# A four-layer convolution kernel: turning the third image and its mask by DMA instead of on TensorE

## The chip, the cores and the metric

The kernel runs on one core of one Trainium2 chip. The metric is the device time of one execution in microseconds (us); the median of three runs of the kernel before is 6415.52 us.

## What is computed

The input holds 8192 images of 8 channels, 16 by 16, in f32. Four layers follow each other, each a residual on a group-normalised input (`_gn`, four groups of two channels). Cut to what matters here:

```python
x = x + _L0_conv_ref(_gn(x), ...)   # tensor-train matrix, 2048 x 2048
x = x + _L1_conv_ref(_gn(x), ...)   # 3x3 convolution, batch norm over all images, relu
x = x + _L2_conv_ref(_gn(x))        # blur, twice, below
x = x + _L3_conv_ref(_gn(x), ...)   # 3x3 convolution, batch norm over all images, relu

mask = jnp.clip(x, 0.0, 1.0)        # _L2_conv_ref
for _ in range(2):
    filtered = blur(mask)
    local_var = jnp.maximum(blur(mask * mask) - filtered * filtered, 0.0)
    edge_weight = jnp.exp(-local_var * 10.0)
    mask = edge_weight * filtered + (1.0 - edge_weight) * mask
return (mask > 0.5).astype(x.dtype)
```

The two batch norms need sums over all images, so the work is cut into three passes over the data.

## The kernel before

A tile is 128 images, one a partition, 2048 values each; there are 64 tiles, and each pass loops over all of them. Pass 1 does layer 0 and the convolution of layer 1. The middle pass (`pass_2`) finishes layer 1, does the blur layer and the convolution of layer 3. Pass 3 finishes layer 3. Between passes the statistics are gathered.

The blur and the convolution need the image with its pixels on the partitions, so data is turned. The blur works on the normalised image x2 (`xhat`), clipped (`mask`). Its result, a mask of zeros and ones (`over`, f16, pixels on partitions), is turned back to rows of images and added to x2, which gives the third image `x3`. `x3` is normalised (`x3hat`), turned again, and split into a high and a low f16 part (`x3T_hi`, `x3T_lo`, high = the f16 rounding, low = the rest), from which TensorE computes the convolution in three products.

In `pass_2` every engine runs a function `slot(t)` for each t, with its instructions in an order written out by hand and with semaphores between engines. A slot works on several tiles at once: the blur of tile t (`unit`, eight of them: two iterations, two halves of the channels, two output halves; a unit is two blurs, of the mask in bank `f` and of its square in bank `q`), the third image of tile t-1, the convolution of tile t-2 (`conv`, four parts n, each into one PSUM bank of `ps`), and the loads for later tiles. The order of TensorE (PE) in a slot is: units (0,0,0) and (0,0,1); conv 0 and 1; turning `over` of t-1; units (0,1,0), (0,1,1); turning `xhat` of t+1; units (1,0,0), (1,0,1); conv 2 and 3; turning `x3hat` of t-1; units (1,1,0), (1,1,1).

Around the convolution, ScalarE (ACT) copies each part to `y3` (`copy_y3`, L1022), VectorE (DVE) takes statistics of `y3` (L1176) and only then goes on with the differences of unit (1,0,1) (L1108, L1114), whose weights ACT computes (L996) just before it makes the high parts (L1081). DVE subtracts the low parts (`x3_low`, L1125). All DMAs are issued by SyncE (SP) on one queue, in program order.

A unit on PE cannot write its bank before DVE has read the one before (`need(pe, diff_done, ...)`), which holds PE to within two units of DVE:

```python
need(pe, diff_done, t.times(8, u - 1))
...
need(pe, var_done, t.times(8, u - 1))
```

Pass 1 already turns its images by DMA transposes. For the second image its steps are: ACT rounds to f16 (L599), GpSimd (POOL) subtracts (L523), SP issues two DMA transposes of 128 x 2048 f16 (L478). For the first image the same is done in quarters (L610, L518, L470).

## Time and profile before

| | |
|---|---|
| median of 3 runs | 6415.52 us (6413.06 to 6416.44) |
| profiled execution | 6415.08 us, span 6413.3 us |
| pass 1 ends | about 3272 us |
| middle pass | about 3320 to 5897 us |
| pass 3 | from about 5928 us |
| busy, whole span | PE 89%, DVE 54%, ACT 41%, POOL 32% |

Times in the views are microseconds from the start of the span. A timeline row gives start, duration, engine, source line and operation, out<-in, and the number of merged instructions; in brackets stands how long the engine had been idle before it and who ended that. Durations in such rows are occupancy, and consecutive instructions overlap a little: the distance between starts is the pace. Names leave out the pass and buffer numbers: `p_b` and `p_a` are the four banks of `ps`, `p_x_hi` in pass 1 is a high part in rows. A row of stretches gives the stretch and its length, the busy time and instructions of PE, PEld (weight loads), DVE, ACT and POOL, the granted TensorE clock as a share of 2.4 GHz, the DMA share and GB/s.

### The profile page before, as it was taken

To read this page: it belongs to the slowest core of one execution; us is meant where nothing else is said; L and a number is where in the kernel's file an instruction comes from. 1 tells how busy PE (TensorE), PEld (TensorE's weight loads), DVE (VectorE), ACT (ScalarE), POOL (GpSimd) and SP (SyncE) were. 2 spreads that over 40 slices of the span, in tenths; PEclk is the share of its full clock that TensorE was granted. 3 is DMA by queue.
4 is the path that set the end of the run, shared out by engine and by line. 5 is a ranking of instruction groups with operands and counts; after the bars stand their busy time and mean duration, and the time that the engine had idled before them with its cause. 6 is when DMAs were issued, how large, how long until landed. Compare 5 with 4: busy or idle time off the path is not lost. (4 is left out here: it accounts for less than half of the span.)

```text
span 6413.3 us, 85204 instructions
## 1 busy us (share of the span) xinstructions
PE 5739.4 (89%) x28328; PEld 3036.1 (47%) x28328; DVE 3475.8 (54%) x6477; ACT 2651.7 (41%) x4163; POOL 2027.6 (32%) x2127
## 2 busy tenths in 40 slices
PE   7999999999999999999949999999999999997000
PEld 4454445444544445444525555555555555554000
DVE  5333333333333333333338888888888888886333
ACT  3111111111111111111127777777777777763777
POOL 2333333333433333333313333333333333331000
PEclk9999999999999999999979999999999999998555
DMA  2444434443443344434432333223333333321999
GB/s 55 100 111 120 100 99 108 119 104 99 106 119 106 99 104 118 109 100 103 112 109 93 112 107 111 106 106 106 106 106 106 106 109 110 110 86 70 420 425 405
DMA packets 662433, 817.47 MB, mean 127 GB/s; under 512 B 575496, under 2 KB 579848, under 8 KB 580104
## 3 DMA queue, kind: packets, MB, share of 16 engines
q1 hardware_dynamic: 662160, 813.78, 40.6%
q8 instruction: 177, 2.90, 0.2%
q14 instruction: 96, 0.79, 0.0%
HBM read 340.74 MB, written 338.69 MB: 106 GB/s over the span
## 5 line engine op out<-in xcount | busy, mean ns | idle before, releaser
L566 PE MATMUL p_tt<-tt_hi,p_xT_hi 128*128 128x512 f16 x4096 | 1553.1, 379 | 24.4 <-DMA p_xT_lo<-p_x_lo 19.6
L566 PE MATMUL p_tt<-tt_lo,p_xT_hi 128*128 128x512 f16 x4096 | 1552.9, 379 | 0.0
L566 PE MATMUL p_tt<-tt_hi,p_xT_lo 128*128 128x512 f16 x4096 | 1552.9, 379 | 0.0
L655 DVE SCALAR_TENSOR_TENSOR p_x<-p_tt,p_x 128x512 f32<-128x512 f32 x256 | 177.0, 692 | 1520.7 <-PE p_tt L566 1520.7
L895 PE MATMUL p_f<-p_mask,p_blur 128*128 128x512 f32 x2048 | 966.6, 594 | 0.9 <-ACT p_fsq L989 0.9
L901 PE MATMUL p_q<-p_sq,p_blur 128*128 128x512 f32 x2048 | 962.5, 592 | 1.0 <-ACT p_sq L1005 1.0
L599 ACT ACTIVATE p_x_hi<-p_hat 128x512 f16<-128x512 f32 x256 | 161.1, 629 | 1938.2 <-DVE p_hat L673 1927.2
L857 POOL TENSOR_TENSOR p_mask<-p_mask,p_step 128x512 f32<-128x512 f32 x256 | 326.8, 1277 | 1352.0 <-DVE p_step L1121 1350.2
L566 PEld LDWEIGHTS p_tt<-tt_hi,p_xT_hi 128*128 128x128 f16 x4096 | 400.9, 98 | 506.8 <-DMA p_xT_lo<-p_x_lo 19.9
L566 PEld LDWEIGHTS p_tt<-tt_hi,p_xT_lo 128*128 128x128 f16 x4096 | 400.9, 98 | 483.7 <-issue 0.7
L566 PEld LDWEIGHTS p_tt<-tt_lo,p_xT_hi 128*128 128x128 f16 x4096 | 400.9, 98 | 475.0 <-issue 0.6
L901 PEld LDWEIGHTS p_q<-p_sq,p_blur 128*128 128x128 f32 x2048 | 389.0, 190 | 491.1 <-issue 472.6
L528 POOL TENSOR_TENSOR p_x_var<-p_x_mv,p_eps 128x1 f32<-128x1 f32 x256 | 106.0, 414 | 1529.2 <-DVE p_x_mv L662 1529.2
L895 PEld LDWEIGHTS p_f<-p_mask,p_blur 128*128 128x128 f32 x2048 | 374.7, 190 | 400.4 <-issue 398.6
L610 ACT ACTIVATE p_x_hi<-p_hat 128x512 f16<-128x512 f32 x256 | 147.1, 621 | 702.7 <-DVE p_hat L646 702.7
L1121 DVE SCALAR_TENSOR_TENSOR p_step<-p_weight,p_step 128x512 f32<-128x512 f32 x512 | 339.5, 683 | 179.9 <-ACT p_weight L996 179.3
L989 ACT ACTIVATE p_fsq<-p_f 128x512 f32<-128x512 f32 x512 | 304.0, 594 | 310.2 <-PE p_f L895 310.2
L1243 ACT ACTIVATE p_relu<-p_y,offset,factor 128x256 f32<-128x256 f32 x512 | 370.2, 806 | 143.7 <-DMA p_y<-y_rows 143.7
L1016 ACT ACTIVATE p_relu<-p_y,offset,factor 128x256 f32<-128x256 f32 x512 | 391.7, 828 | 60.3 <-DMA p_y<-y_rows 55.4
L585 PE MATMUL p_cv<-conv_hi,p_x1T_hi 128*128 128x256 f16 (+2 forms) x1408 | 376.0, 279 | 19.2 <-ACT p_y L619 12.3
L585 PE MATMUL p_cv<-conv_lo,p_x1T_hi 128*128 128x256 f16 (+2 forms) x1408 | 385.2, 278 | 0.0
L585 PE MATMUL p_cv<-conv_hi,p_x1T_lo 128*128 128x256 f16 (+2 forms) x1408 | 375.2, 278 | 0.0
(119 smaller groups left out, 8946.1 us busy)
## 6 DMA issues: line engine op xcount, KB each, us to landing
x_rows<-p_x SPq DMA_DIRECT2D x128, 1024.0 KB, 6.2
y_rows<-p_y SPq DMA_DIRECT2D x128, 1024.0 KB, 4.1
p_y<-y_rows SPq DMA_DIRECT2D x128, 1024.0 KB, 7.0
p_x<-x_rows SPq DMA_DIRECT2D x128, 1024.0 KB, 7.4
p_x<-in_x_dram SPq DMA_DIRECT2D x64, 1024.0 KB, 8.5
out_dram<-p_relu SPq DMA_DIRECT2D x64, 1024.0 KB, 9.1
p_xT_hi<-p_x_hi SPq DMA_TRANSPOSE x256, 2.4
p_xT_lo<-p_x_lo SPq DMA_TRANSPOSE x256, 2.5
```

The costliest lines, as they stand in the source:

```text
L566: last = nc.tensor.matmul(tt_ps[n % 2][:], a[:, k, :], group(b[:, k, :], n), start=(k == 0 and i == 0), stop=(k == BLOCKS - 1 and i == 2))
L585: last = nc.tensor.matmul(cv_ps[n % 2][:, o:o + P * (j1 - j0)], a[:, w_in, :], b[:, P * j0:P * j1], start=(i == 0 and v == 0), stop=(i == ...
L599: act.activation(part_of(x1_hi, g), hat[:, (g + 1) % 2, :].rearrange("p (w k) -> p w k", w=W), ACT.Copy).then_inc(x1_hi_done, 1)
L610: act.activation(group(x_hi, g), hat[:, g % 2, :], ACT.Copy).then_inc(x_hi_done, 1)
L655: dve.scalar_tensor_tensor(group(x1[:], g).rearrange("p (n k) -> p n k", k=W), tt_ps[g % 2][:].rearrange("p (k n) -> p n k", k=W), 1.0 / T ...
L857: pool.tensor_tensor(m, m, step[:, u, :], ALU.add).then_inc(mask_done, 1)
L895: last = nc.tensor.matmul(f_ps[o][:], blur[:, h, P * o:P * o + P], flat(part(mask, t.place(2), cg, h)), start=(h == 0), stop=(h == 1))
L901: last = nc.tensor.matmul(q_ps[o][:], blur[:, h, P * o:P * o + P], flat(part(sq, it, cg, h)), start=(h == 0), stop=(h == 1))
L989: act.activation(fsq[:, u % 4, :], f_ps[o][:], ACT.Square).then_inc(fsq_done, 1)
L1016: return act.activation(relu[:, HW * c:HW * c + HW].rearrange("b (h w) -> b h w", w=W), ys[:, t.place(2), :, H * c:H * c + H].rearrange("b ...
L1121: dve.scalar_tensor_tensor(step[:, u, :], weight[:, u % 4, :], 1.0, step[:, u, :], ALU.min, ALU.mult).then_inc(step_done, 1)
L1243: last = act.activation(relu[:, t.place(4), HW * c:HW * c + HW].rearrange("b (h w) -> b h w", w=W), ys[:, t.place(4), :, H * c:H * c + H]. ...
```

## The change

`over` and the split `x3` are turned by DMA transposes issued by SP; TensorE no longer turns them. `over` goes to a new buffer `over_rows` (two transposes of 128 x 1024 f16 a tile), from which DVE adds. `x3hat` is now written in the order of the convolution's rows (its reading of `x3` then steps 16 elements), ACT makes the high part and GpSimd the low part in rows, and two transposes of 128 x 2048 f16 a tile bring them to `x3T_hi` and `x3T_lo`. DVE's `x3_low` goes. The weights overwrite `var`, the banks of `ps` are used in their natural order, and some waits of the banks are on other events. The core of the diff:

```diff
-        x3hat = sb("p2_x3hat", [P, FEAT])
+        x3hat = sb("p2_x3hat", [P, W, CH])
...
-        weight = sb("p2_weight", [P, 4, UNIT])
...
+        over_rows = sb("p2_over_rows", [P, C, 2, P], F16)
+        x3_hi, x3_lo = sb("p2_x3_hi", [P, W, CH], F16), sb("p2_x3_lo", [P, W, CH], F16)
...
-        ps = ps[2:] + ps[:2]
-        rows_ps = [bank[:].bitcast(F16) for bank in ps[2:]]
...
+                    sp.wait_ge(over_done, t.times(2))
+                    sp.sem_inc(turn_clear, 1)
+                    need(sp, x3_done, t.times(2, -2))
+                    sp.sem_inc(turn_clear, 1)
+                    for o in range(2):
+                        sp.dma_start_transpose(out=over_rows[:, :, o, :], in_=flat(over[:, o])).then_inc(over_in, 16)
                     sp.wait_ge(x3_done, t.times(2))
                 if exists(f, tiles):
                     sp.dma_start(xs[:, f.place(4)], x1_d[f.times(1)]).then_inc(x_in[f.place(4)], 16)
                 if exists(t - 1, tiles):
                     sp.dma_start(x3_d[t.times(1, -1)], x3[:]).then_inc(x3_stored, 16)
+                    sp.wait_ge(x3_lo_done, t.times(4))
+                    sp.sem_inc(turn_clear, 1)
+                    need(sp, conv_done, t.times(4, -4))
+                    sp.sem_inc(turn_clear, 1)
+                    for out, rows in ((x3T_hi, x3_hi), (x3T_lo, x3_lo)):
+                        sp.dma_start_transpose(out=out[:], in_=rows[:].rearrange("p w k -> p (w k)")).then_inc(x3T_in, 16)
                 if exists(t - 2, tiles):
                     sp.wait_ge(y3_done, t.times(4, -4))
                     sp.dma_start(y3_d[t.times(1, -2)], y3[:].rearrange("p w k -> p (w k)")).then_inc(y3_stored, 16)
...
+            def low_x3(t, g):
+                pool.wait_ge(x3_hi_done, t.times(4, g + 1))
+                need(pool, x3T_in, t.times(32))
+                pool.tensor_tensor(part_of(x3_lo, g), part_of(x3hat, g), part_of(x3_hi, g), ALU.subtract).then_inc(x3_lo_done, 1)
...
+                if prv:
+                    for k in range(GROUPS):
+                        low_x3(t - 1, k)
...
-                if n >= 2 and exists(t + 1, tiles):
-                    pe.wait_ge(mask_in, t.times(4, n + 5))
-                elif n >= 2 and exists(t - 1, tiles):
-                    pe.wait_ge(x3_done, t.times(2, n - 3))
-
+                if n >= 2 and exists(t + 3, tiles):
+                    pe.wait_ge(mask_in, t.times(4, n + 13))
+                elif n < 2 and exists(t + 2, tiles):
+                    pe.wait_ge(mask_in, t.times(4, n + 9))
+                elif exists(t - 1, tiles):
+                    pe.wait_ge(y3_done, t.times(4, n - 3))
+                if n == 0:
+                    pe.wait_ge(x3T_in, t.times(32, 32))
                 steps = list(conv_steps(n))
                 for i, (w_in, j0, j1) in enumerate(steps):
-                    if w_in % 4 == 0 or i == 0:
-                        pe.wait_ge(x3_lo_done, t.times(4, max(n, w_in // 4) - 7))
                     at = P * (w_in - 1 + j0 - 4 * n)
...
-                    conv(t, 0)
-                    conv(t, 1)
-                if prv:
-
-                    for j in range(2):
-                        if old:
-                            pe.wait_ge(x3_lo_done, t.times(4, j - 5))
-
-                        pe.wait_ge(over_done, t.times(2, j - 1))
-                        for k in range(8):
-                            last = nc.tensor.transpose(rows_ps[j][:, P * k:P * k + P], over[:, k % 2, CG * j + k // 2, :], ident16)
-                        last.then_inc(tr_over, 1)
+                    conv(t - 2, 0)
+                    conv(t - 2, 1)
...
-                        if j >= 2 and prv:
-                            pe.wait_ge(x3_done, t.times(2, j - 3))
-                        elif old:
+                        if old and j < 2:
                             pe.wait_ge(y3_done, t.times(4, j - 7))
+                        elif exists(t - 3, tiles):
+                            pe.wait_ge(y3_done, t.times(4, j - 11))
                         else:
                             need(pe, mask_in, t.times(4, j + 1))
...
-                    conv(t, 2)
-                    conv(t, 3)
-                if prv:
-
-                    pe.wait_ge(x3hat_done, t.times(1))
-                    for j in range(4):
-                        if old and (j >= 2 or not nxt):
-                            pe.wait_ge(y3_done, t.times(4, j - 7))
-                        elif nxt:
-                            pe.wait_ge(mask_in, t.times(4, j + 5))
-
-                        for k in range(4):
-                            last = nc.tensor.transpose(ps[j][:, P * k:P * k + P], blocks_of(x3hat[:])[:, :, 4 * j + k], ident)
-                        last.then_inc(tr_x3, 1)
...
-                act.activation(weight[:, u % 4, :], var[:, u % 4, :], ACT.Exp, scale=-10.0).then_inc(weight_done, 1)
+                act.activation(var[:, u % 4, :], var[:, u % 4, :], ACT.Exp, scale=-10.0).then_inc(weight_done, 1)
...
+            def normalise(t):
+                need(act, tr_mask, t.times(4))
+                act.wait_ge(rooted[0], t.times(1, 1))
                 for g in range(GROUPS):
-                    last = act.activation(group(out, g), group(source, g), ACT.Identity, bias=shift[i][:, g:g + 1],
-                                          scale=rstd[i][:, g:g + 1])
-                last.then_inc(done, 1)
+                    last = act.activation(group(xhat[:], g), group(xs[:, t.place(4)], g), ACT.Identity, bias=shift[0][:, g:g + 1],
+                                          scale=rstd[0][:, g:g + 1])
+                last.then_inc(xhat_done, 1)
+
+            def normalise_x3(t):
+                need(act, x3_lo_done, t.times(4))
+                act.wait_ge(rooted[1], t.times(1, 1))
+                for g in range(GROUPS):
+                    act.activation(part_of(x3hat, g), group(x3[:], g).rearrange("p (k w) -> p w k", w=W), ACT.Identity,
+                                   bias=shift[1][:, g:g + 1], scale=rstd[1][:, g:g + 1]).then_inc(x3hat_done, 1)
+
+            def high_x3(t):
+                need(act, x3T_in, t.times(32))
+                need(act, x3_lo_done, t.times(4))
+                for g in range(GROUPS):
+                    act.wait_ge(x3hat_done, t.times(4, g + 1))
+                    act.activation(part_of(x3_hi, g), part_of(x3hat, g), ACT.Copy).then_inc(x3_hi_done, 1)
...
-                    for j in range(4):
-                        act.wait_ge(tr_x3, t.times(4, j - 3))
-                        act.activation(x3T_hi[:, 4 * j:4 * j + 4, :], ps[j][:].rearrange("p (k b) -> p k b", k=4),
-                                       ACT.Copy).then_inc(x3_hi_done, 1)
+                    high_x3(t - 1)
...
-            def x3_low(t, j):
-                dve.wait_ge(x3_hi_done, t.times(4, j + 1))
-                dve.tensor_tensor(x3T_lo[:, 4 * j:4 * j + 4, :], ps[j][:].rearrange("p (k b) -> p k b", k=4),
-                                  x3T_hi[:, 4 * j:4 * j + 4, :], ALU.subtract).then_inc(x3_lo_done, 1)
...
-                need(dve, tr_over, t.times(2, cg - 1))
+                need(dve, over_in, t.times(32))
...
+                    need(dve, x3hat_done, t.times(4, -4))
+                    dve.wait_ge(over_in, t.times(32))
                     for j in range(2):
-                        dve.wait_ge(tr_over, t.times(2, j - 1))
-                        dve.tensor_tensor(x3[:, 1024 * j:1024 * j + 1024], rows_ps[j],
-                                          xs[:, (t - 1).place(4), 1024 * j:1024 * j + 1024], ALU.add).then_inc(x3_done, 1)
+                        at = slice(FEAT // 2 * j, FEAT // 2 * j + FEAT // 2)
+                        dve.tensor_tensor(x3[:, at], over_rows[:].rearrange("p c o b -> p (c o b)")[:, at],
+                                          xs[:, (t - 1).place(4), at], ALU.add).then_inc(x3_done, 1)
...
-                if prv:
-                    for j in range(4):
-                        x3_low(t - 1, j)
```

On TensorE, at the end of the convolution in a slot (names in brackets are the semaphores waited for), the kernel before has the turning of `x3hat` between the last product and the unit (1,1,0):

```order
L918 MATMUL p_a<-conv_hi,p_x3T_lo 128x256
L967 REGISTER_ALU
L972 REGISTER_ALU [waits p2_x3hat_done]
L975 MATMUL p_b<-ident,p_x3hat 128x128 [waits p2_mask_in]
L975 MATMUL p_b<-ident,p_x3hat 128x128 x3
L972 REGISTER_ALU
L975 MATMUL p_b<-ident,p_x3hat 128x128 [waits p2_mask_in]
L975 MATMUL p_b<-ident,p_x3hat 128x128 x3
L975 MATMUL p_a<-ident,p_x3hat 128x128 [waits p2_y3_done]
L975 MATMUL p_a<-ident,p_x3hat 128x128 x3
```

After the change the unit follows the last product directly (lines are those of the changed file):

```order
L943 MATMUL p_b<-conv_hi,p_x3T_lo 128x256
L73 REGISTER_ALU
L919 MATMUL p_f<-p_mask,p_blur 128x512 [waits p2_mask,p2_diff,p2_fsq]
L919 MATMUL p_f<-p_mask,p_blur 128x512
L925 MATMUL p_q<-p_sq,p_blur 128x512 [waits p2_sq1,p2_var]
```

The turning has gone, so the last convolution part and unit (1,1,0) are neighbours. Four units later, in the next slot, the first convolution part comes after the changed kernel's new wait:

```order
L925 MATMUL p_q<-p_sq,p_blur 128x512
L934 REGISTER_ALU
L938 REGISTER_ALU [waits p2_mask_in]
L943 MATMUL p_a<-conv_hi,p_x3T_hi 128x256 [waits p2_x3T_in]
L943 MATMUL p_a<-conv_lo,p_x3T_hi 128x256
```

It waits for `p2_x3T_in`, the landing of both transposes, where the kernel before waited part by part for DVE (`p2_x3_lo`).

On SyncE, one slot of the kernel before is this (`y_rows` and `x_rows` are the DRAM arrays):

```order
L814 DMA p_y<-y_rows 128x2048
L816 REGISTER_ALU
L818 DMA p_x<-x_rows 128x2048 [waits p2_x3_done]
L820 ISA
L820 DMA x_rows<-p_x 128x2048
L822 REGISTER_ALU
L823 DMA y_rows<-p_y 128x2048 [waits p2_y3_done]
L825 ISA [waits p2_y3_stats]
L825 DMA y_stats<-p_y_st 128x48
```

And this is the same slot after the change:

```order
L818 DMA p_y<-y_rows 128x2048
L820 REGISTER_ALU
L825 DMA_TRANSPOSE p_over_rows<-p_over 128x8x128 [waits p2_over,p2_x3_done]
L825 DMA_TRANSPOSE p_over_rows<-p_over 128x8x128
L828 DMA p_x<-x_rows 128x2048 [waits p2_x3_done]
L830 ISA
L830 DMA x_rows<-p_x 128x2048
L831 REGISTER_ALU
L836 DMA_TRANSPOSE p_x3T_hi<-p_x_hi 128x16x128 [waits p2_x3_lo,p2_conv]
L836 DMA_TRANSPOSE p_x3T_lo<-p_x_lo 128x16x128
L839 DMA y_rows<-p_y 128x2048 [waits p2_y3_done]
L841 ISA [waits p2_y3_stats]
```

The store of `y3` now stands behind the transposes of `x3`, and the transposes of `over` stand behind that store, the statistics and the load of the next `y`.

## Rows read from the trace of the kernel before

**Rows 1.** Busy time of each engine, 600 us of the middle pass.

```profile
4000.00:4600.00 600.00, 600.00 (x2700) 336.39 (x2699) 491.60 (x946) 428.60 (x673) 192.17 (x211) 1.00 0.31 109
```

**Rows 2.** Timeline of TensorE, one slot of the middle pass.

```profile
4001.47 1.88 PE L895 MATMUL p_f<-p_mask,p_blur 128*128 128x512 f32 x4
...
4015.21 0.27 PE L918 MATMUL p_b<-conv_hi,p_x3T_hi 128*128 128x256 f16 x1
...
4018.97 1.06 PE L939 MATMUL p_a<-ident,p_over 128*128 128x128 f16 x16
4019.86 1.94 PE L895 MATMUL p_f<-p_mask,p_blur 128*128 128x512 f32 x4
...
4039.16 1.06 PE L975 MATMUL p_b<-ident,p_x3hat 128*128 128x128 f32 x8
...
4040.97 1.88 PE L895 MATMUL p_f<-p_mask,p_blur 128*128 128x512 f32 x4
```

**Rows 3.** Timeline of ScalarE, behind the end of the convolution.

```profile
4043.38 1.18 ACT L996 ACTIVATE p_weight<-p_var 128x512 f32<-128x512 f32 x2
4044.46 1.06 ACT L1081 ACTIVATE p_x3T_hi<-p_b 128x512 f16<-128x512 f32 x2
```

**Rows 4.** Timeline of VectorE, the same slot.

```profile
4020.93 2.35 DVE L1149 TENSOR_TENSOR p_x<-p_a,p_x 128x1024 f32<-128x1024 f16 x2
...
4035.39 0.68 DVE L1114 SCALAR_TENSOR_TENSOR p_var<-p_q,p_fsq 128x512 f32<-128x512 f32 x1
4040.00 2.71 DVE L1176 BATCH_NORM_STATS2 p_y_st<-p_y 128x6 f32<-128x256 f32 x8 [3.92 <-ACT p_y L1022]
...
4043.21 0.68 DVE L1114 SCALAR_TENSOR_TENSOR p_var<-p_q,p_fsq 128x512 f32<-128x512 f32 x1
```

**Rows 5.** Timeline of pass 1, its first tile: rounding, subtraction, transpose.

```profile
87.50 1.15 ACT L610 ACTIVATE p_x_hi<-p_hat 128x512 f16<-128x512 f32 x2 [13.09 <-DVE p_hat L646]
88.20 2.26 POOL L518 TENSOR_TENSOR p_x_lo<-p_hat,p_x_hi 128x512 f16<-128x512 f32 x2 [1.32 <-ACT p_x_hi L610]
...
89.53 1.33 SPq L470 DMA_TRANSPOSE p_xT_hi<-p_x_hi  x1
```

**Rows 6.** Timelines of SP and PE, pass 1's last transposes, queue empty.

```profile
3251.75 1.89 SPq L478 DMA_TRANSPOSE p_x1T_hi<-p_x_hi  x1
3253.68 2.57 SPq L478 DMA_TRANSPOSE p_x1T_lo<-p_x_lo  x1
3256.30 0.87 SPq L492 DMA_DIRECT2D y_rows<-p_y  x1
3258.54 0.39 PE L585 MATMUL p_cv<-conv_hi,p_x1T_hi 128*128 128x256 f16 x1 [6.89 <-DMA p_x1T_lo<-p_x_lo]
```

**Rows 7.** The same stretch by microsecond: engines, clock and DMA.

```profile
3256.00:3257.00 1.00, 0.00 (x0) 0.00 (x0) 0.00 (x0) 0.00 (x0) 0.00 (x0) 0.97 1.16 214
...
3258.00:3259.00 1.00, 0.46 (x3) 0.33 (x4) 0.00 (x0) 0.00 (x0) 0.00 (x0) 0.50 0.95 401
...
3263.00:3264.00 1.00, 1.00 (x5) 0.54 (x4) 0.00 (x0) 0.00 (x0) 0.00 (x0) 0.62 0.00 0
```

**Rows 8.** Timeline of SP in pass 1, transposes behind a store and a load.

```profile
1219.82 0.40 SPq L485 DMA_DIRECT2D x_rows<-p_x  x1
1220.43 0.36 SPq L487 DMA_DIRECT2D p_x<-in_x_dram  x1
1224.30 5.16 SPq L478 DMA_TRANSPOSE p_x1T_hi<-p_x_hi  x1
1229.50 1.91 SPq L478 DMA_TRANSPOSE p_x1T_lo<-p_x_lo  x1
```

**Rows 9.** DMA issues, 1000 to 2000 us: count, median us to landing.

```profile
p_x1T_lo<-p_x_lo SPq DMA_TRANSPOSE x20, 4.4
```

**Rows 10.** ScalarE by form in the middle pass: busy us, mean ns.

```profile
L1016 ACT ACTIVATE p_relu<-p_y,offset,factor 128x256 f32<-128x256 f32 x120 | 92.0, 829 | 0.0
...
L1011 ACT ACTIVATE p_x3hat<-p_x,p_shift,p_rstd 128x512 f32<-128x512 f32 x60 | 43.9, 806 | 0.0
```

More of the change, by code:

```diff
@@ L802, in flat, with part_of @@
             return ap.rearrange("p c b -> p (c b)")
+        def part_of(rows, g):
+            return rows[:, :, CH // GROUPS * g:CH // GROUPS * g + CH // GROUPS]
         @block.sync
@@ L923, in slot @@
             def slot(t):
-                cur, nxt, prv, old = (exists(t + k, tiles) for k in (0, 1, -1, -2))
+                cur, nxt, old = (exists(t + k, tiles) for k in (0, 1, -2))
                 if cur:
@@ L962, in slot @@
                 if old:
[L963 to L976 removed]
+                    conv(t - 2, 2)
+                    conv(t - 2, 3)
                 if cur:
@@ L994, in weigh @@
                 act.wait_ge(var_done, t.times(8, u + 1))
-                need(act, step_done, t.times(8, u - 3))
-                act.activation(weight[:, u % 4, :], var[:, u % 4, :], ACT.Exp, scale=-10.0).then_inc(weight_done, 1)
+                act.activation(var[:, u % 4, :], var[:, u % 4, :], ACT.Exp, scale=-10.0).then_inc(weight_done, 1)
             def square(t, it, cg):
@@ L1031, in slot @@
                 if nxt:
-                    need(act, tr_mask, t.times(4, 4))
-                    normalise(t + 1, 0, xhat[:], xs[:, (t + 1).place(4)], xhat_done)
+                    normalise(t + 1)
                 if cur:
@@ L1061, in slot @@
                 if prv:
-                    need(act, tr_x3, t.times(4, -4))
-                    normalise(t - 1, 1, x3hat[:], x3[:], x3hat_done)
+                    normalise_x3(t - 1)
                 if cur:
@@ L1112, in differences @@
                 dve.wait_ge(q_done, t.times(8, u + 1))
-                need(dve, weight_done, t.times(8, u - 3))
+                need(dve, step_done, t.times(8, u - 3))
                 dve.scalar_tensor_tensor(var[:, u % 4, :], q_ps[o][:], 1.0, fsq[:, u % 4, :], ALU.mult, ALU.subtract).then_inc(var_done, 1)
@@ L1120, in weighted @@
                 dve.wait_ge(diff_done, t.times(8, u + 1))
[L1121 to L1126 removed]
+                dve.scalar_tensor_tensor(step[:, u, :], var[:, u % 4, :], 1.0, step[:, u, :], ALU.min, ALU.mult).then_inc(step_done, 1)
             def threshold(t, cg):
[L1130 removed]
+                need(dve, over_in, t.times(32))
                 for o in range(2):
```

8 lines of the change are left out of this document (3 added, 5 removed).

## The prediction

> **What bounds the kernel now.** I read the busy times of a stretch of the middle pass first [rows 1]: TensorE (PE) is busy for all 600 us of it at full clock, VectorE (DVE) for 82%, ScalarE (ACT) for 71%, GpSimd (POOL) for 32%. So the middle pass runs at the pace of PE. The timeline of PE then gives the slot [rows 2]: unit (1,1,0) starts at 4001.47 and again at 4040.97, so a slot takes 39.50 us. In it the turning of the mask takes 4018.97 to 4019.86, 0.89 us, and the turning of `x3hat` 4039.16 to 4040.97, 1.81 us. The timelines of ACT and DVE [rows 3, 4] show what follows the end of the convolution at 4039.16; pass 1 shows what a rounding, a subtraction on POOL and a pair of transposes cost one after the other [rows 5 to 8].
>
> **What it removes.** PE loses 0.89 + 1.81 = 2.70 us a slot. Were PE still never idle, the slot would be 36.80 us. DVE loses four subtractions, which costs or gives nothing as long as it isn't the bound. The weights' new place and the banks' order change no duration.
>
> **The first new path: end of convolution to the next convolution.** Time 0 is the end of convolution parts 2 and 3. All of what follows stands behind it in ACT's and DVE's own order, as before. DVE starts the statistics of `y3` at 0.84 (4040.00) and ends the variance of unit (1,0,1) at 4.73 (4043.21 + 0.68) [rows 4]; ACT makes its weights and starts the high parts at 5.30 (4044.46) [rows 3]. Before, PE turned `x3hat` in the first 1.81 us of this; now it runs on, so it reaches the next convolution sooner, and this path doesn't shorten.
>
> From there I take pass 1. A low part on POOL starts 0.70 after its high part (87.50, 88.20), which gives 6.00; three more at half of 2.26 give 9.39; the transpose is issued 1.33 after the last low part starts (88.20, 89.53), which gives 10.72 [rows 5]. The pair of 128 x 2048 transposes, issued at 3251.75 on an empty queue, let PE go on at 3258.54, 6.79 later [rows 6]. Nothing should stand in the queue ahead of it, since the load of x and the store of x3 were issued half a slot earlier. So the next convolution can start at 10.72 + 6.79 = 17.51.
>
> PE has only four units to do in that time, 4001.47 to 4015.21 = 13.74 us [rows 2]. It waits 3.8 us. The rest of its slot is 4015.21 to 4039.16 less 0.89, 23.06 us. The slot by this path is 17.51 + 23.06 = 40.57 us, 1.07 more than before. Break-even of this path is a chain shorter by 1.07 us.
>
> A rule of the Trainium skill speaks against this number. The rate that the trace shows for a pair is 214 GB/s [rows 7], so its 1.05 MB take 4.9 us. The Trainium skill, Advanced Engine Details and Errata, section X-Bar Transpose (TRN2), has transposes as fast as regular DMAs, at 350 to 400 GB/s; by it the pair would take about 2 us less, an estimate, and the slot would be some 38.5 us, faster than before. I go by the trace, which has 64 such pairs in pass 1.
>
> **The second new path: the mask's transposes behind the queue.** SP issues in program order. Behind the pair for x3 come the store of y3, at 3256.30 - 3251.75 = 4.55 behind the pair's first issue [rows 6], so at 15.27; then the statistics and the load of the next y; only then the mask's pair, whose mask DVE has ready by then. In pass 1 a store issued at 1219.82, a load at 1220.43 and a pair behind them: its second half is issued at 1229.50 and lands 4.4 later at 1233.9, 14.08 after the store [rows 8, 9]. While the load is in flight the first transpose sits 5.16 us in issue. The mask's pair has half the data, 2.4 us less. So it lands 11.7 behind the store, at 26.95; bounds are 24.5 (2 us sooner if the y load is quicker than the x load of pass 1) and 29 (no saving for half the data).
>
> DVE adds the mask to x2 then, and from this addition to the end of the variance of unit (1,0,0) it is without a pause, 4020.93 to 4035.39 + 0.68 = 15.14 us; the `y3` statistics come next [rows 4]. They start 0.84 behind the end of the convolution. That closes a loop: 26.95 + 15.14 - 0.84 = 41.25 us a slot. PE waits for DVE in it, because a unit can't overwrite a bank before its difference is taken. What waited 3.92 us in front of the statistics before [rows 4] is the slack that this uses up.
>
> **Smaller terms.** ACT's four normalisations of x3 now read with steps of 16 elements. The trace has a step only in `relu`, 829 ns for 256 elements, against 806 ns for 512 in sequence [rows 10]. The cost is between nothing and 4 x 0.85 = 3.4 us; ACT lies beside DVE for most of it, and I take 0.25 us on the path (upper bound 1.7). The rounding from SBUF instead of PSUM and the addition from SBUF I take as before. POOL gets 4.5 us more a slot, from 32% to some 43%, in a stretch where it was idle. At the end of the pass both transfers stand bare once: 4.4 for the mask's pair, 6.79 for the other, the subtractions 1.33 + 3.39, less 2.70 on PE and some 2.4 for DVE's, about 11 us in all.
>
> **The sum.** Slot 41.25 + 0.25 = 41.5 us, 2.0 more than 39.50, in 62 slots that hold both a blur and a convolution: 124 us. With 11 at the end, on the profiled execution's 6415.08 us, which is 0.4 below the median of the runs: 6550 us.
>
> **Rivals.**
> - Only the first path counts, since the mask lands by 26.3: 40.57 us a slot, 62 x 1.07 + 11 = 77 us, 6492. For it: the y load of the middle pass may be quicker. Chance 0.2.
> - The queue is worse, or the stepping costs ACT in full: 42.9 us a slot and up, 62 x 3.4 + 11 = 222 us, 6637. For it: transposes wait for what is ahead, as the 5.16 us show. Chance 0.15.
> - The clock. PE fell idle at 3258.54 - 6.89 = 3251.65; in the microsecond from 3256 the clock still shows 0.97, from 3258 it shows 0.50, and in the one from 3263 it comes back, some 4.9 us after PE resumed [rows 6, 7]. That cost half of the 4.9, 2.4 us. If the wait at each convolution did the same, the slot would be 43.9 and the time 6415 + 62 x 4.4 + 11 = 6699. Against it: a wait of 3.8 us is shorter than the 4.4 to 5.3 after which it fell there. The Trainium skill, TensorE: Matmul & The Clock Gate, section HAM oscillation, describes such a fall in each turn of a loop that waits for a DMA; no row here has it repeated. Chance 0.07.
> - Other side: the transposes move at the rate of plain DMAs, 401 GB/s in the store behind the last pair [rows 7]. The pair is 4.9 - 2.6 = 2.3 us shorter, the mask's 1.1, and the y store starts 2.3 sooner: paths 38.3 and 37.8. At 38.3: -74 + 8 = 6349 us. It decides from the point at which the first chain is under 16.4 us and the mask lands by 25.2. Against it: the rates in pass 1. With all else that could make the chain short, down to PE's bound of 36.8 (62 x -2.7 + 11 = 6259): chance 0.13.
> - It comes out even, both loops at 39.1 to 39.5: chance 0.06.
>
> **How the numbers follow.** The forecast, slots of 40.9 to 42.3, has 0.39 (6513 to 6600). A difference under 0.2%, 13 us, can't be told from none. Faster 0.13, same 0.06, slower 0.81. The range runs from 6400, which leaves out nearly all of the faster cases, to 6650, which leaves out most of the clock's: 0.8 between.
>
> **What would show it.** In the changed profile: PE idle of 3 to 4 us at the first product of convolution 0, released by the DMA to `x3T_lo`; about 6.8 us from the issue of `x3T_hi` to it; the issue of the mask's first transpose stretched well over 2 us by the y load; DVE idle before the addition of the mask by 2 to 4 us; the idling before the `y3` statistics near nothing; slots of 41.5 us; the mean clock still 1.00. I'd be wrong if the transposes of the middle pass land in under 5 us as a pair, if the mask's pair passes the y load, or if PE's clock falls in each slot.

## The result

The changed kernel takes 6837.78 us (median of 4 runs, 6834.99 to 6840.92) against 6415.98 us before (4 runs, 6413.06 to 6418.51): a ratio of 1.0658, interval 1.0639 to 1.0676. It is slower by 422 us. The forecast had the sign, and 134 us of it.

The middle pass holds all of the loss. Its first and last product of `f` (min/median/max ns, first and last start), before and then after:

```profile
L895 PE MATMUL p_f<-p_mask,p_blur x2048: 592/592/917, 3351.9 to 5860.6; 128*128 128x512 f32 x187
```

```profile
L919 PE MATMUL p_f<-p_mask,p_blur x2048: 592/592/1193, 3351.6 to 6257.6; 128*128 128x512 f32 x187
```

From first to last is 2508.7 us before and 2906.0 us after, 397 us more, or 6.3 us in each of 63 slots. The last `y3` statistics start at 5894.9 before (34.3 us behind the last `f`), and after at

```profile
L1184 DVE BATCH_NORM_STATS2 p_y_st<-p_y x512: 405/409/430, 3454.7 to 6315.9; 128x6 f32<-128x256 f32 x171
```

58.3 us behind it, another 24 us. 397 + 24 = 421.

**One slot of the changed kernel.** Busy time, clock and DMA by stretch (the first row answers to [rows 1]):

```profile
4000.00:4600.00 600.00, 518.29 (x1918) 264.52 (x1917) 425.32 (x761) 395.82 (x575) 271.55 (x236) 0.93 0.46 126
...
4024.00:4025.00 1.00, 0.00 (x0) 0.00 (x0) 0.00 (x0) 0.00 (x0) 0.00 (x0) 0.56 1.15 285
4025.00:4030.00 5.00, 4.90 (x23) 3.10 (x24) 0.00 (x0) 0.60 (x1) 0.00 (x0) 0.50 1.00 331
4030.00:4031.00 1.00, 1.00 (x5) 0.46 (x4) 0.00 (x0) 0.00 (x0) 0.00 (x0) 0.52 0.88 314
4031.00:4032.00 1.00, 1.00 (x10) 0.80 (x8) 0.00 (x0) 0.09 (x1) 0.00 (x0) 1.00 1.14 261
```

PE is no longer the bound, and behind its wait the granted clock is at the lower level, 1.2 GHz, until 4031. The timelines of one slot, engine by engine. PE (answers to [rows 2]):

```profile
4004.26 1.88 PE L919 MATMUL p_f<-p_mask,p_blur 128*128 128x512 f32 x4
...
4017.15 1.88 PE L925 MATMUL p_q<-p_sq,p_blur 128*128 128x512 f32 x4
4025.10 0.39 PE L943 MATMUL p_a<-conv_hi,p_x3T_hi 128*128 128x256 f16 x1 [6.07 <-DMA p_x3T_lo<-p_x_lo]
...
4031.72 1.94 PE L919 MATMUL p_f<-p_mask,p_blur 128*128 128x512 f32 x4
...
4071.73 0.40 PE L943 MATMUL p_a<-conv_hi,p_x3T_hi 128*128 128x256 f16 x1 [5.86 <-DMA p_x3T_lo<-p_x_lo]
```

ACT and POOL (answer to [rows 3, 5]):

```profile
4009.55 2.17 ACT L1029 ACTIVATE p_x_hi<-p_x3hat 128x512 f16<-128x512 f32 x4
```

```profile
4010.32 7.51 POOL L885 TENSOR_TENSOR p_x_lo<-p_x3hat,p_x_hi 128x512 f16<-128x512 f32 x4 [3.34 <-ACT p_x_hi L1029]
```

SP, its issues (answer to [rows 6, 8]):

```profile
4018.00 1.96 SPq L836 DMA_TRANSPOSE p_x3T_hi<-p_x_hi  x1
4020.01 3.42 SPq L836 DMA_TRANSPOSE p_x3T_lo<-p_x_lo  x1
4023.54 0.53 SPq L839 DMA_DIRECT2D y_rows<-p_y  x1
...
4025.13 0.64 SPq L818 DMA_DIRECT2D p_y<-y_rows  x1
4026.12 5.54 SPq L825 DMA_TRANSPOSE p_over_rows<-p_over  x2
```

DVE (answers to [rows 4]):

```profile
4005.09 2.71 DVE L1184 BATCH_NORM_STATS2 p_y_st<-p_y 128x6 f32<-128x256 f32 x8 [1.32 <-ACT p_y L1038]
...
4013.70 3.12 DVE L1132 SCALAR_TENSOR_TENSOR p_step<-p_var,p_step 128x512 f32<-128x512 f32 x2
...
4033.06 0.69 DVE L1132 SCALAR_TENSOR_TENSOR p_step<-p_var,p_step 128x512 f32<-128x512 f32 x1 [10.98 <-ACT p_var L998]
4033.70 3.44 DVE L1157 TENSOR_TENSOR p_x<-p_over_rows,p_x 128x1024 f32<-128x1024 f16 x2
```

Counted from the convolution's end at 4004.26, against the first path of the prediction:

| step | forecast | after |
|---|---|---|
| `y3` statistics start | 0.84 | 0.83 |
| high parts start | 5.30 | 5.29 |
| low parts start | 6.00 | 6.06 |
| a low part | 1.13 | 1.88 |
| pair issued | 10.72 | 13.74 |
| pair to conv 0 | 6.79 | 7.10 |
| conv 0 starts | 17.51 | 20.84 |
| conv 0 and 1 | 3.76 | 6.62 |
| slot by this path | 40.57 | 46.63 |

The last line is from one conv 0 to the next, 4025.10 to 4071.73. Two differences make up the 6.06 us to within 0.2: conv 0 starts 3.3 us late, nearly all of it through the low parts, and conv 0 and 1 run at the lower clock, 2.9 us.

This slot lost more to the clock than most. The starts of the products on TensorE, slot by slot from 3500 to 5800 us (50 to 58 slots), give these means; "runs" are those of the next section:

| mean, us | before | after | run 1 | run 2 | run 5 | run 7 |
|---|---|---|---|---|---|---|
| end of the convolution to conv 0 | 15.54 | 20.65 | 20.42 | 17.74 | 18.26 | 17.73 |
| conv 0 and 1 | 3.76 | 5.96 | 4.40 | 4.50 | 3.76 | 3.77 |
| from there to conv 2 | 16.43 | 15.54 | 15.54 | 15.55 | 15.56 | 15.81 |
| conv 2 and 3 | 3.76 | 3.76 | 4.02 | 3.99 | 3.81 | 4.16 |
| slot | 39.49 | 45.91 | 44.37 | 41.77 | 41.40 | 41.48 |

In the kernel after, the chain to conv 0 is 3.1 us over the forecast of 17.51, the clock costs 2.2 us in the mean, and all that follows is as forecast (19.30 against 23.06 - 3.76).

The DMA pair behaved nearly as forecast. GpSimd did not. The page's groups say that the low parts take 1890 ns in the mean, with DVE's `weighted` instructions at 909 ns (683 before) and conv 0's products at 370 ns:

```profile
L1132 DVE SCALAR_TENSOR_TENSOR p_step<-p_var,p_step 128x512 f32<-128x512 f32 x512 | 455.2, 909 | 671.7 <-ACT p_var L998 671.0
...
L943 PE MATMUL p_a<-conv_hi,p_x3T_hi 128*128 128x256 f16 (+2 forms) x704 | 258.7, 370 | 393.6 <-DMA p_x3T_lo<-p_x_lo 393.6
...
L885 POOL TENSOR_TENSOR p_x_lo<-p_x3hat,p_x_hi 128x512 f16<-128x512 f32 x256 | 476.6, 1890 | 233.1 <-ACT p_x_hi L1029 233.1
```

### The profile page after: what moved, and what is told of

It reads as the page before. It is cut to its first block and busy times, and to the rows that moved or that the text cites. A ratio compares the mean times of both kernels' runs of the same rounds, so it can differ in the third digit from the quotient of the medians.

```text
span 6836.2 us, 81511 instructions
## 1 busy us (share of the span) xinstructions
PE 5744.4 (84%) x26280; PEld 2909.8 (43%) x26280; DVE 3490.0 (51%) x6221; ACT 2788.8 (41%) x4163; POOL 2529.7 (37%) x2383
## 5 line engine op out<-in xcount | busy, mean ns | idle before, releaser
L1132 DVE SCALAR_TENSOR_TENSOR p_step<-p_var,p_step 128x512 f32<-128x512 f32 x512 | 455.2, 909 | 671.7 <-ACT p_var L998 671.0
L873 POOL TENSOR_TENSOR p_mask<-p_mask,p_step 128x512 f32<-128x512 f32 x256 | 349.1, 1364 | 987.0 <-DVE p_step L1132 985.2
L943 PE MATMUL p_a<-conv_hi,p_x3T_hi 128*128 128x256 f16 (+2 forms) x704 | 258.7, 370 | 393.6 <-DMA p_x3T_lo<-p_x_lo 393.6
L885 POOL TENSOR_TENSOR p_x_lo<-p_x3hat,p_x_hi 128x512 f16<-128x512 f32 x256 | 476.6, 1890 | 233.1 <-ACT p_x_hi L1029 233.1
L998 ACT ACTIVATE p_var<-p_var 128x512 f32<-128x512 f32 x512 | 319.5, 625 | 172.9 <-DVE p_var L1125 172.8
```

The source lines that it names most:

```text
L873: pool.tensor_tensor(m, m, step[:, u, :], ALU.add).then_inc(mask_done, 1)
L885: pool.tensor_tensor(part_of(x3_lo, g), part_of(x3hat, g), part_of(x3_hi, g), ALU.subtract).then_inc(x3_lo_done, 1)
L943: last = nc.tensor.matmul(ps[n][:, at:at + P * (j1 - j0)], a[:, w_in, :], b[:, P * j0:P * j1], start=(i == 0 and v == 0), stop=(i == len(s ...
L998: act.activation(var[:, u % 4, :], var[:, u % 4, :], ACT.Exp, scale=-10.0).then_inc(weight_done, 1)
L1132: dve.scalar_tensor_tensor(step[:, u, :], var[:, u % 4, :], 1.0, step[:, u, :], ALU.min, ALU.mult).then_inc(step_done, 1)
```

## The experiments

**Theory.** The low parts on GpSimd and VectorE's instructions with two inputs in SBUF (`weighted`, `threshold`) hold each other up; this makes the chain to conv 0 3 us longer, and PE's wait long enough for the clock to fall. The mask rows' transposes are hidden. **Rivals.** GpSimd is slow because of its access pattern; the queue with the mask pair costs the time; something common (DMA share, SBUF) bounds.

| run | what | us | ratio to before | mean clock | first to last `f`, per slot against before |
|---|---|---|---|---|---|
| after | | 6838 | 1.0658 | 0.922 | +6.3 |
| 1 | PE filled while it waits | 6746 | 1.0513 | 0.945 | +4.8 |
| 2 | low parts on VectorE | 6585 | 1.0263 | 0.941 | +2.4 |
| 3 | low parts by `w`, contiguous | 6845 | 1.0670 | 0.922 | +6.3 |
| 4 | mask rows alone by DMA | 6367 | 0.9924 | 0.949 | -0.8 |
| 5 | 2 and 1 together | 6563 | 1.0228 | 0.949 | +2.0 |
| 6 | third image alone by DMA | 6900 | 1.0753 | 0.926 | +7.3 |
| 7 | VectorE still during the low parts | 6560 | 1.0222 | 0.945 | +2.0 |
| 8 | 2, conv 0 and 1 later | 6586 | 1.0261 | 0.943 | +2.5 |
| 9 | 8, addition later | 6396 | 0.9967 | 0.948 | -0.7 |
| 10 | 5, addition later | 6715 | 1.0463 | 0.940 | +4.4 |
| 11 | step moved to the casts | 6876 | one time | 0.919 | +6.9 |
| 12 | 9, two squares earlier | 6376 | 0.9938 | 0.948 | -1.0 |

**Run 1, the clock.**

```diff
                 if n == 0:
+                    for _ in range(20):
+                        nc.tensor.matmul(ps[0][:, 0:3 * P], ident16, c_hi[:, 0:3 * P], start=True, stop=True)
                     pe.wait_ge(x3T_in, t.times(32, 32))
```

> The changed kernel with 20 products of 128x384 f16 (20 x 0.162 = 3.2 us of TensorE work, results unused) put just ahead of the wait for the x3 transposes, to show what the clock costs. Theory (the clock fell in each slot because TensorE idled 6.07 us, and the rest of the slot's path is unchanged): idle before convolution 0 shrinks to about 2.9 us, the granted clock stays 1.00 in the middle pass, the first convolution pair takes 3.8 us instead of 6.6, a slot takes 43.3 us instead of 46.2, the kernel about 6838 - 62 x 2.9 = 6660 us. Rival (the fall costs nothing, since the wait at the next convolution absorbs it): the clock stays up and the time stays within 20 us of 6838.

92 us came back, ratio 1.0513 (1.0495 to 1.0530). Conv 0 starts in two slots in which the clock held:

```profile
4011.43 0.28 PE L945 MATMUL p_a<-conv_hi,p_x3T_hi 128*128 128x256 f16 x1 [2.78 <-DMA p_x3T_lo<-p_x_lo]
...
4055.19 0.28 PE L945 MATMUL p_a<-conv_hi,p_x3T_hi 128*128 128x256 f16 x1 [2.56 <-DMA p_x3T_lo<-p_x_lo]
```

The first product takes 0.28 us where it took 0.39. The gain is 1.5 us a slot, not 2.9, for two reasons that the table of means shows. The clock cost 2.2 us in the mean slot, not the 2.9 of the slot above; and the filling did not hold it everywhere: it still fell in 22 of 52 slots, behind idle times of 2.5 to 2.8 us, and conv 0 and 1 take 4.40 us in the mean. ScalarE's copy of conv 0 now waits for the store of the `y3` before it:

```profile
ACT p_y L1040 <- DMA y_rows<-p_y: 58.9, 9, 7.0
```

But from conv 1 to conv 2 TensorE takes 15.54 us as before, and conv 2 and 3 are only 0.26 longer, so this wait costs it little. The clock has a share of at least 92 us, less than expected of it.

**Run 2, another engine.**

```diff
-                pool.tensor_tensor(part_of(x3_lo, g), part_of(x3hat, g), part_of(x3_hi, g), ALU.subtract).then_inc(x3_lo_done, 1)
...
+                dve.tensor_tensor(part_of(x3_lo, g), part_of(x3hat, g), part_of(x3_hi, g), ALU.subtract).then_inc(x3_lo_done, 1)
...
                     threshold(t, 0)
+                if prv:
+                    for k in range(GROUPS):
+                        low_x3(t - 1, k)
+                if cur:
                     differences(t, 1, 1, 1)
```

> The changed kernel with the low part of x3 subtracted on VectorE (four of 0.6 us, ahead of the difference of unit (1,1,1)) instead of GpSimd; transposes unchanged. Theory (GpSimd's subtraction is held up by VectorE instructions with two SBUF inputs, which cost 3.0 us of the path, and the longer idling let the clock fall, 2.9 us): the path from the end of the convolution to the next is about 17.8 us instead of 20.8, TensorE idles about 4 us, the clock mostly holds, a slot takes 40.3 to 43 us; 6480 to 6640 us. Rival (GpSimd is slow because of the chunked rows, which VectorE would feel too): VectorE's subtractions take over 1 us each and the time stays above 6750.

6584.54 us, as expected: 253 us of the 422 came back. PE's wait for the pair is 2.6 to 3.5 us instead of 6. Even so the clock still fell in 25 of 55 slots, as in this one:

```profile
4684.32 0.39 PE L935 MATMUL p_a<-conv_hi,p_x3T_hi 128*128 128x256 f16 x1 [2.67 <-DMA p_x3T_lo<-p_x_lo]
```

```profile
4684.00:4687.00 3.00, 2.68 (x10) 1.48 (x11) 1.07 (x2) 0.39 (x1) 1.26 (x1) 0.50 1.00 341
```

**Run 3, the access pattern.**

```diff
-                pool.tensor_tensor(part_of(x3_lo, g), part_of(x3hat, g), part_of(x3_hi, g), ALU.subtract).then_inc(x3_lo_done, 1)
+                pool.tensor_tensor(rows_of(x3_lo, g), rows_of(x3hat, g), rows_of(x3_hi, g), ALU.subtract).then_inc(x3_lo_done, 1)
```

`rows_of(rows, g)` is `rows[:, 4 * g:4 * g + 4, :]`, 512 elements in sequence; the high parts are cut the same way.

> The changed kernel with high and low part of x3 cut by w (four pieces of 512 elements in sequence) instead of by channel groups (16 runs of 32). Theory (contention with VectorE, not the access pattern): GpSimd's four subtractions still take about 7.5 us together, the time stays within 30 us of 6838. Rival (the access pattern): 4 x 1.15 us, the path is 3 us shorter, 6650 us or less.

6845.23 us, and the low parts still take 1.9 us (count, busy us, mean ns):

```profile
L888 POOL TENSOR_TENSOR p_x_lo<-p_x3hat,p_x_hi 128x512 f16<-128x512 f32 x217 | 408.0, 1909 | 185.6 <-ACT p_x_hi L1032 185.6
```

The pattern is not the reason.

**Runs 4 and 6, the halves.** Run 4 is the kernel before with the mask rows alone by DMA; run 6 is the kernel after with the mask rows on PE again. The core of run 4 (run 6 is its reverse, in the kernel after):

```diff
+                    for o in range(2):
+                        sp.dma_start_transpose(out=over_rows[:, :, o, :], in_=flat(over[:, o])).then_inc(over_in, 16)
...
-                        for k in range(8):
-                            last = nc.tensor.transpose(rows_ps[j][:, P * k:P * k + P], over[:, k % 2, CG * j + k // 2, :], ident16)
```

> The kernel before with one half of the change: the mask rows are turned by DMA transposes, the third image stays with TensorE and VectorE. Theory (the mask's transposes are off the path while no x3 transposes stand in the queue): they land about 4.5 us after the mask is done and some us ahead of VectorE's need, TensorE stays busy, a slot takes 39.50 - 0.89 = 38.6 us, 6416 - 55 = 6361 us. Rival (VectorE waits for the mask and holds TensorE up): 6416 or more, with VectorE idle before the addition of the mask.

> The changed kernel with the mask rows turned on TensorE again (two PSUM banks, 16 transposes of 0.11 us a tile), the third image by DMA. The mask rows alone by DMA made the kernel before 49 us faster. If the loss lies wholly in the third image's chain (high, low on GpSimd, DMA pair, conv 0), the time stays at 6820 to 6900 us, the 0.9 us a slot of PE's transposes being added to a slot that PE's end still sets. If the mask pair in the queue was a part of the loss (its place behind the third image's pair), the time falls below 6750 us.

Run 4: 6367.28 us, ratio 0.9924 (0.9907 to 0.9940), 49 us faster. PE is busy in all of 2300 us at clock 1.00; the transposes cost nothing that anyone waits for:

```profile
3500.00:5800.00 2300.00, 2300.00 (x9641) 1264.88 (x9641) 1984.97 (x3678) 1670.35 (x2597) 808.64 (x826) 1.00 0.38 120
```

Run 6: 6900.21 us, at the end of the range expected, 484 us slower than before. The halves add up: 484 - 49 = 435, measured 422. The third image's half carries the whole loss.

**Run 5, both remedies.** Run 2 with run 1's filling.

> The low parts on VectorE, and the 20 filling matmuls of 128x384 ahead of the wait for the third image's transposes. Both were tried alone: 6585 us with the low parts on VectorE, 6746 us with the filling alone. If the granted clock that falls in some slots is a part of what is left, holding it gives back up to 2.8 us in those slots: 6490 to 6560 us with conv 0 and 1 at 3.8 us in every slot. If what is left is the chain itself (the wait before conv 0, 2.6 us of its slot of 41.8), the time stays at 6575 to 6600 us.

6563.12 us, between the two ranges. Only 21 us more came back. The granted clock of 3500 to 5800 us, for the kernel after and runs 1, 2, 5, 7 and 10:

```profile
3500.00:5800.00 2300.00, 1986.29 (x7308) 1012.00 (x7306) 1629.99 (x2910) 1516.34 (x2205) 1036.85 (x903) 0.93 0.46 126
3500.00:5800.00 2300.00, 2141.66 (x8609) 1111.77 (x8608) 1650.68 (x3005) 1559.12 (x2282) 1051.23 (x930) 0.98 0.48 131
3500.00:5800.00 2300.00, 2115.23 (x8038) 1072.86 (x8037) 1808.00 (x3417) 1655.01 (x2426) 706.75 (x771) 0.98 0.51 139
3500.00:5800.00 2300.00, 2268.64 (x9223) 1174.93 (x9223) 1810.76 (x3440) 1665.11 (x2447) 709.33 (x773) 1.00 0.51 140
3500.00:5800.00 2300.00, 2123.50 (x8088) 1072.43 (x8087) 1689.96 (x3206) 1658.85 (x2437) 957.21 (x995) 0.99 0.52 140
3500.00:5800.00 2300.00, 2184.85 (x8701) 1136.80 (x8699) 1765.41 (x3265) 1577.33 (x2315) 666.75 (x735) 0.97 0.48 132
```

Of these runs, in run 5 alone it holds in every slot, and conv 0 and 1 are 0.7 us shorter than in run 2. But conv 0 now follows the filling without idle time and starts 0.5 us later than in run 2 (7.3 us behind the issue of the pair instead of 6.8, medians), so little of the 0.7 is left. What holds the slot 1.9 us above before is still the third image's chain, now 17.7 to 18.3 us long, where PE has 13.74 us of work.

**Run 7, contention alone.** The low parts stay on GpSimd.

```diff
                     differences(t, 1, 1, 0)
+                if cur and prv:
+                    dve.wait_ge(x3_lo_done, t.times(4))
+                if cur:
                     weighted(t, 1, 0, 0)
```

> The changed kernel with one wait more: VectorE stands still from its difference (1,1,0) until GpSimd's four low parts are done, so that no VectorE instruction with two SBUF inputs runs beside them. Contention theory: the low parts take 1.15 to 1.2 us each as in the first pass (not 1.6 to 2.2), the third image's pair is issued 2.5 to 3 us earlier, and the time falls to 6640 to 6790 us, although VectorE gives up some 4 us a slot. Rival (GpSimd is slow at this place for another reason, such as ScalarE's or the DMA's traffic in SBUF): low parts stay at 1.6 us or more, and the time is 6838 us or more.

6559.77 us, ratio 1.0222 (1.0205 to 1.0239): one wait more, 278 us less, and better than expected (6640 to 6790). VectorE stands still, and PE behind it:

```profile
4004.97 1.29 DVE L1132 SCALAR_TENSOR_TENSOR p_step<-p_var,p_step 128x512 f32<-128x512 f32 x2 [4.67 <-POOL p_x_lo L885]
```

```profile
4008.17 2.48 PE L919 MATMUL p_f<-p_mask,p_blur 128*128 128x512 f32 x4 [2.46 <-issue]
```

The groups of 3400 to 5900 us:

```profile
L1132 DVE SCALAR_TENSOR_TENSOR p_step<-p_var,p_step 128x512 f32<-128x512 f32 x482 | 340.1, 716 | 400.2 <-POOL p_x_lo L885 278.1 <-ACT p_var L998 111.6
...
L885 POOL TENSOR_TENSOR p_x_lo<-p_x3hat,p_x_hi 128x512 f16<-128x512 f32 x240 | 268.8, 1153 | 142.2 <-ACT p_x_hi L1029 142.2
...
L943 PE MATMUL p_a<-conv_hi,p_x3T_hi 128*128 128x256 f16 x660 | 177.3, 278 | 4.2 <-DMA p_x3T_lo<-p_x_lo 2.0
```

A low part takes 1153 ns, the 1.13 us of pass 1, and the pair is issued 10.4 us behind the convolution (median) instead of 13.7. Conv 0's products are back at 278 ns. This does not show that the clock holds once the wait for the pair is short: the idle time has moved ahead of a unit of the blur, and the clock still fell behind it in 19 of 55 slots (0.99 in the mean, in the rows under run 5), against all 50 of the kernel after.

Run 7 keeps away every instruction of VectorE, not only those with two operands in SBUF. Two other traces tell these apart, with another instruction of GpSimd, its update of `mask`. In the kernel before, 186 of 250 updates ran beside VectorE instructions with at most one input in SBUF, and took 1.27 to 1.28 us, as the 63 that ran beside none did; the one beside a two-input instruction took 1.78. In run 4, where VectorE adds the mask rows from SBUF, the 63 that ran beside that addition took 1.78 to 2.25 us. By the Trainium skill, SBUF — State Buffer, section Who interferes with whom, a VectorE instruction with two SBUF inputs contends with a GpSimd instruction that reads SBUF; the trace agrees, 1890 ns against 1153.

**Runs 8, 9 and 10, what is left.** In run 8 conv 0 and 1 come behind units (0,1,0) and (0,1,1), so the third image's chain has 6.9 us more, and the mask pair stands ahead of the y load. Run 9 also moves VectorE's addition of the mask rows, and the statistics behind it. Run 10 does that to run 5.

```diff
+                if cur:
+                    unit(t, 0, 1, 0)
+                    unit(t, 0, 1, 1)
                 if old:
                     conv(t - 2, 0)
                     conv(t - 2, 1)
-                if cur:
-                    unit(t, 0, 1, 0)
-                    unit(t, 0, 1, 1)
```

```diff
+                    differences(t, 0, 1, 0)
+                    differences(t, 0, 1, 1)
+                    weighted(t, 0, 1, 0)
                 if prv:
...
                         dve.tensor_tensor(x3[:, at], over_rows[:].rearrange("p c o b -> p (c o b)")[:, at],
                                           xs[:, (t - 1).place(4), at], ALU.add).then_inc(x3_done, 1)
-                if cur:
-                    differences(t, 0, 1, 0)
                 if prv:
                     dve.wait_ge(x3_done, t.times(2))
                     norm_stats(t - 1, 1, x3[:])
-                if cur:
-                    differences(t, 0, 1, 1)
-                    weighted(t, 0, 1, 0)
```

> The low parts on VectorE; conv 0 and 1 moved behind the units (0,1,0) and (0,1,1), which gives the third image's chain the 6.9 us of two units more; the mask's turning in PSUM banks 2, 3, 0, 1; the mask pair ahead of the y load in SyncE's queue. If the loss is the length of this chain and of nothing else (a bandwidth, a clock that falls whatever waits), TensorE has no wait for it, its clock holds at 1.00, and the slot is TensorE's 36.8 us or VectorE's some 36 to 38.6 us: 6260 to 6400 us, with 6367 us (mask rows alone by DMA) as the mark to beat. If the DMA transposes disturb more than the chain, it stays above 6450 us.

> The kernel with the late conv 0 and 1 (6586 us), and one thing more: VectorE adds the mask rows to the residual, and takes the statistics of it, behind its work on units (0,1,0) and (0,1,1) instead of ahead of it. In the kernel with the late conv VectorE waited 3.4 to 4.0 us a slot for the mask pair to land, ScalarE then waited for VectorE, and TensorE 2.6 us for ScalarE's copy. If the mask pair is the second chain that held all the variants at 6560 to 6590 us, this lets it land behind 3.3 us of other work: no wait of TensorE over 0.5 us, slot 36.8 to 38 us, 6240 to 6330 us. If something common to all of them bounds (the DMA engines at a share of 0.5, SBUF), it stays at 6550 us or more.

> The same late addition put into the kernel with the low parts on VectorE and the filling matmuls (6563 us); conv 0 and 1 stay where they are. The third image's chain is as it was (TensorE waits for it in each slot), so: if that chain (2.6 us or less of waiting beyond TensorE's own work) bounds, the time stays near 6563 us or rises, since the later statistics push the chain back; if the mask pair bounded it, it falls to 6440 to 6520 us.

Run 8 missed: 6585.79 us, no better than run 2, although PE no longer waits for the pair. Its waits (total us, times, longest, 4000 to 4600 us) name the next chain, from the mask pair to VectorE, ScalarE and PE:

```profile
ACT p_var L990 <- DVE p_var L1119: 113.5, 46, 4.1
...
DVE p_x L1156 <- DMA p_over_rows<-p_over: 48.1, 14, 4.4
...
PEld p_a L964 <- ACT p_y L1030: 39.4, 14, 3.2
```

Run 9: 6395.96 us, ratio 0.9967 (0.9954 to 0.9979), 190 us from moving the addition and its statistics. Expected were 6240 to 6330; the slot gained 3.1 us, but doesn't reach PE's own work:

```profile
4000.00:4600.00 600.00, 583.80 (x2251) 294.67 (x2250) 516.62 (x953) 459.86 (x681) 197.57 (x212) 1.00 0.56 151
```

Run 10 went the other way, 6714.74 us: the later statistics push back the third image's chain, and PE waits 2.0 us a slot for ScalarE behind it. Behind this wait, as short as it is, the clock fell in 35 of 53 slots. So there are two chains of nearly the same length: relieving the third image's (run 8) or the mask's at its cost (run 10) gains nothing, relieving both (run 9) gains 190 us. The load of the DMA engines as a limit common to all variants is ruled out with it: their share is 0.56 in run 9 and was 0.46 in the kernel after.

**Run 11, stepped reads.**

```diff
-                    act.activation(part_of(x3hat, g), group(x3[:], g).rearrange("p (k w) -> p w k", w=W), ACT.Identity,
+                    act.activation(group(x3hat[:], g), group(x3[:], g), ACT.Identity,
...
-                    act.activation(part_of(x3_hi, g), part_of(x3hat, g), ACT.Copy).then_inc(x3_hi_done, 1)
+                    act.activation(part_of(x3_hi, g), turned(g), ACT.Copy).then_inc(x3_hi_done, 1)
```

> The changed kernel with the normalised third image written and read straight, and the step of 64 bytes put on the reads of the high and low parts instead. If ScalarE pays for a stepped read of f32 wherever it stands: normalising 0.81 us an instruction (now 1.26), the high parts 0.95 to 1.05 us (now 0.54); the third image's chain gets 1.8 us longer, and GpSimd's low parts show whether its reads pay too: 6838 to 6980 us. If the cost belonged to the normalising alone, the high parts stay near 0.55 us and the time at 6750 to 6838 us.

6876.41 us, one time, inside the first range. The cost moved with the step (busy us, mean ns): normalising 1263 ns in the kernel after, 800 here, and the high parts 614 ns there, 1085 here. The low parts on GpSimd, whose read steps too, took 1937 ns in the mean against 1890.

```profile
L1032 ACT ACTIVATE p_x_hi<-p_x3hat 128x512 f16<-128x512 f32 x52 | 52.5, 1085 | 0.0
...
L1024 ACT ACTIVATE p_x3hat<-p_x,p_shift,p_rstd 128x512 f32<-128x512 f32 x52 | 37.9, 800 | 0.0
```

**Run 12, a better order.** In run 9 the squares of units (0,1,1) and (1,0,0) stood behind ScalarE instructions that wait for GpSimd; here they stand ahead.

```diff
-                    square(t, 1, 0)
                     fsquare(t, 0, 1, 1)
+                    square(t, 1, 0)
...
-                if prv:
-                    normalise_x3(t - 1)
                 if cur:
                     fsquare(t, 1, 0, 0)
+                if prv:
+                    normalise_x3(t - 1)
```

> The kernel with late conv and late addition (6396 us), and two squares of ScalarE moved ahead of instructions that make it wait: that of unit (0,1,1) ahead of the square of the mask (which waited 1.2 us for GpSimd's update), that of unit (1,0,0) ahead of the normalising of the third image (which waited 2.2 us for GpSimd, and then runs 4.8 us). TensorE's units took 3.5 to 4.2 us there instead of 3.43. If the slot of 38.4 us is made by these waits, it falls towards TensorE's own work, 37 to 38 us: 6310 to 6375 us, against 6367 us with the mask rows alone by DMA. If it doesn't depend on them, 6385 to 6405 us.

6376.29 us, ratio 0.9938 (0.9924 to 0.9951): 20 us less, just above the range's end of 6375. Run 4's 6367 us is still the lowest, but the ratios' intervals of the two runs overlap (0.9907 to 0.9940 for run 4), so the order of these two is open. No run shows a gain from the third image by DMA on top of the mask rows.

## Why the prediction was wrong

- **What bounds, what PE loses.** Right. Run 4 shows that PE's pace holds where nothing new waits: -0.8 us a slot for 0.89 us of turning removed.
- **The step that failed: the low parts.** "Three more at half of 2.26", 1.13 us each, was taken from a stretch of pass 1 in which VectorE was waiting. Here they measure 1.88 us, since VectorE runs two-input instructions beside them; the pair is issued 13.74 us behind the convolution, not 10.72. The prediction put POOL's work "in a stretch where it was idle", and looked at POOL alone. With that term restored, run 7 takes 6560 us, and 6550 was forecast; this closeness is in part luck, as run 7 also makes VectorE stand still for 4.6 us a slot, and the end is 13 us longer than forecast.
- **The rival of the clock (0.07) came true, for a reason it lacked.** It was argued away because 3.8 us of waiting is shorter than the 4.4 to 5.3 us after which the clock fell [rows 6, 7]. The input failed, since the wait was 6.07 us, and so did the argument: in runs 1, 2, 7 and 10 the clock fell in 22 of 52, 25 of 55, 19 of 55 and 35 of 53 slots behind idle times of 2.0 to 3.5 us. So 3.8 us of waiting left no safe margin. The Trainium skill, TensorE: Matmul & The Clock Gate, section HAM oscillation, describes this fall in each turn of a loop that waits for a DMA, and the trace of the kernel after agrees: 0.50 behind the wait, mean 0.93. Rival and forecast weren't independent: 3 us more of chain brought 2.2 us of clock with it in the mean.
- **The pair.** Right: 7.10 us to conv 0 in the slot shown, 6.80 in the median of all, against 6.79. The rival with transposes at the rate of plain DMAs is refuted.
- **The mask's path, 41.25 us.** The forecast went by this path, and it did not bind in the kernel after: VectorE waits 0.5 us a slot for the mask rows, where 2 to 4 were forecast, as ScalarE, in line behind the late conv 0, holds it for 10.98 us. With the low parts cured (runs 2, 5 and 7) it is still not the one that sets the slot. VectorE then waits 1.8 to 2.1 us for the mask rows and has 0.4 to 0.6 us of idle time left in front of the `y3` statistics, while conv 0 starts 17.7 to 18.3 us behind the convolution; that is the first path, forecast at 17.51. The two are within a microsecond of each other, and run 8 shows that the second binds as soon as the first is relieved. So the 2.0 us a slot of runs 5 and 7 have the size of the forecast, but mostly by the path that it set second.
- **Stepping.** Taken 0.25 us on the path; ACT's instructions grew by 4 x 0.46 = 1.8 us, inside the bounds of 0 and 3.4. No run took it out of the path alone.
- **The end.** 11 us forecast, 24 measured. It is longer in every variant with the third image by DMA (54 to 59 us from the last `f` to the last statistics); of what it is made up was not tried.

The sum, per slot, goes by the first path: 40.57 forecast, 3.1 more to conv 0 (3.0 of it the low parts, 4 x 0.75), and 2.2 for the clock, is 45.9, 6.4 above before. Over all 63 slots, the first ones included, the mean is 6.3, and with 24 us at the end this makes 421. The 2.0 of the mask's path are no term of it.

## What to carry to other kernels

The price of an instruction on GpSimd holds only for the neighbours it had in the row it was read from: before moving one, list what VectorE runs at that time, and count its instructions that read two SBUF operands. Once the slack of a chain is used up, a price that is too low can be paid twice, here 3.0 us a slot in the chain and 2.2 in TensorE's clock; a rival that was argued away by a margin falls with the number that made the margin, and one fall of the clock behind a long wait doesn't show that shorter waits are safe. Name the path that sets the slot in the changed kernel before trusting a total that comes out right. And a DMA transpose is free only where all of its path, issue to use, fits beside other work: the mask rows' did (49 us gained), the third image's did not, even after the reorderings of runs 8, 9 and 12.
